# Moving PSUM evictions of the attention stage from ScalarE to VectorE in a fused adaLN, attention and mixture-of-experts kernel

### What is the reference?

```python
qkv = x @ w_in + b_in                      # D = 1024 -> 3 * 1024
q, k, v = jnp.split(qkv, 3, axis=-1)       # 16 heads of 64
attn = jnp.einsum('bhqd,bhkd->bhqk', q, k) / math.sqrt(hd)
attn = jnp.where(causal[None, None], attn, -jnp.inf)
attn = jax.nn.softmax(attn, axis=-1)
out = jnp.einsum('bhqk,bhkd->bhqd', attn, v)
return out.transpose(0, 2, 1, 3).reshape(b, s, d) @ w_out + b_out
```

### Which lines change?

The evictions of Q (times 0.125) and K, 128x512 each, and the scaling of the attention output, 128x64, are instructions of VectorE instead of ScalarE. Place, order in the program and operands stay.

```diff
-                    sca(lambda e, nt=nt, pb=pb, dst0=dst0, scf=(0.125 if part == 0 else 1.0):
-                            e.activation(arena_e[:, dst0 + nt * 512:dst0 + (nt + 1) * 512],
-                                         PS[pb][:, 0:512], Act.Copy, scale=scf),
-                        [(m_ps[pb], 0, 512)],
-                        [(m_e, dst0 + nt * 512, dst0 + (nt + 1) * 512)])
+                    if part == 0:
+                        vec(lambda e, nt=nt, pb=pb, dst0=dst0: e.tensor_scalar_mul(
+                                arena_e[:, dst0 + nt * 512:dst0 + (nt + 1) * 512],
+                                PS[pb][:, 0:512], 0.125),
+                            [(m_ps[pb], 0, 512)],
+                            [(m_e, dst0 + nt * 512, dst0 + (nt + 1) * 512)])
+                    else:
+                        vec(lambda e, nt=nt, pb=pb, dst0=dst0: e.tensor_copy(
+                                arena_e[:, dst0 + nt * 512:dst0 + (nt + 1) * 512],
+                                PS[pb][:, 0:512]),
+                            [(m_ps[pb], 0, 512)],
+                            [(m_e, dst0 + nt * 512, dst0 + (nt + 1) * 512)])
...
                         vec(lambda e, pb=pb: e.reciprocal(smalls[:, 1:2], PS[pb][:, 64:65]),
                             [(m_ps[pb], 64, 65)], [(m_sm, 1, 2)])
-                        sca(lambda e, pb=pb, qt=qt, qb=qb, hh=hh: e.activation(
+                        vec(lambda e, pb=pb, qt=qt, qb=qb, hh=hh: e.tensor_scalar_mul(
                                 arena_d[:, D_AT + (qt * 4 + qb) * 128 + hh * 64:
                                         D_AT + (qt * 4 + qb) * 128 + hh * 64 + 64],
-                                PS[pb][:, 0:64], Act.Copy, scale=smalls[:, 1:2]),
+                                PS[pb][:, 0:64], smalls[:, 1:2]),
```

### What does the profiler show before the change?

The page is one execution under the profiler, slowest core; times in us unless marked ns, Lnnn a source line. Parts: engine busy times, 40 slices in busy tenths (PEclk is TensorE's granted clock), DMA queues, the critical chain, the costliest instruction groups (busy, mean ns, idle before and its releaser), DMA issues.

```text
span 6602.6 us, 80491 instructions; the slowest of 8 cores (6592.9 to 6602.6 us)
## 1 busy us (share of the span) xinstructions
PE 5194.9 (79%) x25690; PEld 2161.6 (33%) x25690; DVE 2550.6 (39%) x6470; ACT 1625.8 (25%) x3246; POOL 112.7 (2%) x142
## 2 busy tenths in 40 slices
PE   2687787773699999999837887777729999999992
PEld 1233333221233333333313333332203333333331
DVE  2322222335444444444432222223454444444442
ACT  1454554320011111111124554552101111111110
POOL 0000000000000000000000000000000000000000
PEclk9856566576899999999956566556859999999996
DMA  6100000321012222122140000004101122221212
GB/s 112 35 6 11 6 6 14 79 63 20 13 27 38 39 39 33 28 37 39 29 134 11 6 6 11 1 15 120 39 1 29 29 39 39 39 31 28 39 20 99
DMA packets 137656, 231.86 MB, mean 35 GB/s; under 512 B 4994, under 2 KB 95234, under 8 KB 136228
## 3 DMA queue, kind: packets, MB, share of 16 engines
q0 software_dynamic: 113888, 142.66, 14.3%
q1 hardware_dynamic: 23364, 84.07, 3.9%
HBM read 335.80 MB, written 33.55 MB: 56 GB/s over the span
## 4 chain that ended last, share of the span: by engine, by line
PE 70%; DVE 11%; issue 7%; ACT 6%; DMA 4%; DVEq 2%; ACTq 0%; SPq 0%; POOL 0%; POOLq 0%
PE ps L301 70%; ACT arena_d L620 2%; ACT arena_d L652 2%; DMA arena_g<-x 1%; DVE moe_tmp L881 1%; DMA arena_a<-wmod 1%; DVE arena_d L888 1%; DVE smalls L650 1%; DVEq L960 1%; DMA arena_g<-xb_scr 1%; DVEq L954 1%; DVE rout L424 1%; DVE brow L574 1%; DMA out<-arena_g 1%; DVE arena_g L923 1%
## 5 line engine op out<-in xcount | busy, mean ns | idle before, releaser
L301 PE MATMUL ps<-arena_b,arena_a 128*128 128x512 bf16 x10240 | 2293.8, 383 | 0.0
L301 PEld LDWEIGHTS ps<-arena_b,arena_a 128*128 128x128 bf16 x10240 | 988.3, 99 | 1227.7 <-issue 97.0
L301 PE MATMUL ps<-arena_a,arena_d 128*128 128x512 bf16 x4608 | 1111.4, 378 | 158.3 <-DVE arena_d L888 120.0
L886 ACT ACTIVATE moe_tmp<-ps 128x512 bf16<-128x512 f32 x576 | 344.1, 597 | 2896.9 <-PE ps L301 2882.3
L910 DVE TENSOR_TENSOR arena_c<-ps,arena_c 128x512 bf16<-128x512 f32 x1088 | 750.8, 691 | 354.8 <-PE ps L301 354.4
L620 ACT ACTIVATE arena_d<-ps,smalls 128x512 bf16<-128x512 f32 (+3 forms) x1280 | 769.7, 625 | 268.8 <-DVE ps L615 129.6
L881 DVE TENSOR_TENSOR moe_tmp<-ps,cb_ring 128x512 bf16<-128x512 f32 x512 | 353.7, 691 | 1109.7 <-PE ps L301 1109.7
L301 PEld LDWEIGHTS ps<-arena_a,arena_d 128*128 128x128 bf16 x4608 | 379.9, 96 | 866.4 <-issue 556.1
L301 PE MATMUL ps<-arena_e 64*128 64x512 bf16 (+3 forms) x1280 | 649.5, 546 | 12.8 <-DVE smalls L596 12.5
L301 PE MATMUL ps<-arena_d 128*128 128x65 bf16 x4352 | 480.6, 237 | 214.4 <-ACT arena_d L620 207.7
L301 PEld LDWEIGHTS ps<-arena_d 128*128 128x128 bf16 x4352 | 287.8, 118 | 676.1 <-issue 661.5
(11 more groups left out here) (129 smaller groups left out, 2227.3 us busy)
## 6 DMA issues: line engine op xcount, KB each, us to landing
arena_a<-w POOLq DMA_DIRECT2D x96, 1024.0 KB, 9.9
arena_g<-x SPq DMA_DIRECT2D x64, 512.0 KB, 4.4
xb_scr<-arena_g SPq DMA_DIRECT2D x32, 512.0 KB, 3.1
arena_g<-xb_scr SPq DMA_DIRECT2D x32, 512.0 KB, 3.4
out<-arena_g SPq DMA_DIRECT2D x32, 512.0 KB, 2.8
arena_a<-wmod POOLq DMA_DIRECT2D x8, 1536.0 KB, 16.7
arena_a<-w_in_re POOLq DMA_DIRECT2D x16, 768.0 KB, 8.7
arena_a<-ws POOLq DMA_DIRECT2D x12, 1024.0 KB, 18.7
```

The source lines that it names most:

```text
L301: e.matmul(o, l, rr, start=st, stop=sp, skip_group_check=sk),
L886: sca(lambda e, t1=t1, p1b=p1b: e.activation(t1, PS[p1b][:, 0:512], Act.Silu), [(m_ps[p1b], 0, 512)], [(m_mt, tsl * 512, (tsl + 1) * 512)])
```

### How long did it take before?

| | before |
|---|---|
| times of the runs, slowest core | 6604.16 and 7073.84 us, median 6839.0 us |
| the profiled execution: time / span | 6604.16 us / 6602.6 us |
| spans of the 8 cores | 6592.9 to 6602.6 us, mean granted clock 0.816 to 0.818 |
| TensorE matmuls busy | 5194.9 us (79%) |
| VectorE busy | 2550.6 us (39%), 6470 instructions |
| ScalarE busy | 1625.8 us (25%), 3246 instructions |
| chain that ended last | PE 70%, DVE 11%, issue 7%, ACT 6%, DMA 4% |

### What was expected?

TensorE was taken as the limit inside a query block, standing still between blocks; gains of 108 and 26 us less 2 us gave 132 us off 6604 us, so 6472 us, range 6425 to 6545 us.

### Faster or slower?

Faster: a run takes 1.6% less time than it did.

| | before | after |
|---|---|---|
| fastest run, slowest core | 6603.35 us | 6488.27 us |
| median of all runs | 6691.71 us (12 runs) | 6597.46 us (13 runs) |
| ratio | 1 | 0.9838, 95% interval 0.9810 to 0.9866 |

The change makes the kernel 1.6% faster, about 107 us (6604 x 0.0162); the fastest runs differ by 115 us.

What follows compares the result with a forecast made beforehand.

Steps and rivals of the forecast that it cites:

- Where the time would be won: At 96 block ends inside a head, the next exponent needs only its scores: 96 x 1.13 = 108 us gained.
- The step that failed: At 16 changes of head and 16 ends of a pair, 0.8 us gained each, 26 us.
- the scaling at about 0.2 us: In VectorE's chain at a block's end, four scalings of about 0.2 us each, beside four reciprocals of 0.165 us.
- the 2 us: Q and K evictions hide under the projection's matmuls; only each pair's last shows, costing 16 x 0.1 = 2 us.
- The clock: TensorE's granted clock in the attention was taken as unchanged.
- The way to the other side: VectorE's self-waits and slower evictions hold back PSUM and masks, 0.3 us net at 128 ends: 6640 us; slower 0.04.

### Why was the prediction right and wrong?

**The main cause.** The kernel became 1.6% faster (ratio 0.9838, interval 0.9810 to 0.9866) because at 96 of the 128 ends of a query block the next block's exponents no longer stand in ScalarE's queue behind four reciprocals and four scalings that take turns through one cell. At one of them the time from one product with V to the next fell from 2.71 to 1.58 us, 96 x 1.13 = 108 us, and TensorE's idle time before the products with V fell by 108.6 us over the run (214.4 to 105.8 us). The two attention stages together went from 1989.5 to 1879.2 us on the same core.

**Where the time would be won: right.** The prediction took the start of the next block's exponent as the wait that ends last, and 1.13 us for each of 96 ends inside a head. With only the scaling moved the stages took 1878.5 us, and with it moved at those 96 ends alone 1878.8 us, so this term carries the whole gain of the attention. With the reciprocals in four cells and the scaling left on ScalarE, the same gap shrank to the same 1.58 us: the alternation was the cost, and moving the work was one way round it. The Trainium skill (Trainium Architecture — The Big Picture, in its section on the NeuronCore) says that each engine has its own instruction stream and that engines synchronize only through semaphores. The trace agrees: before, ScalarE's scaling at 714.51 starts once VectorE's reciprocal of 714.25 is done. The exponents, whose scores were begun at 712.87, stood behind that scaling and started at 714.72.

**The step that failed: 0.8 us at each of the 16 changes of head and 16 ends of a pair, 26 us.** The prediction expected a gain there although VectorE's own work follows. It measured nothing: TensorE's idle time there was 60.0 us before and 60.0 us after in front of the transposes, 12.5 and 12.8 us in front of the scores that wait for a head's shift, and the kernel with the scalings of these 32 ends left on ScalarE was as fast in the attention (1878.8 against 1878.5 us). There what comes next is not an exponent that can pass by, but VectorE's own copy, mask or cast, which stands behind the chain on either engine. So the length of the chain itself counts, and it did not shrink. A change of head before, timeline of core 5 (L650 is the reciprocal, L596 the copy):

```profile
812.60 0.17 DVE L650 RECIPROCAL smalls<-ps 128x1 f32<-128x1 f32 x1 [0.51 <-ACT arena_d L652]
813.28 0.17 DVE L650 RECIPROCAL smalls<-ps 128x1 f32<-128x1 f32 x1 [0.51 <-ACT arena_d L652]
813.38 0.16 DVE L596 COPY smalls<-ps 128x1 f32<-128x1 f32 x1
```

A change of head after, timeline of core 5 (L657 is the reciprocal, L659 the scaling, L603 the copy, L622 the mask):

```profile
779.81 0.17 DVE L657 RECIPROCAL smalls<-ps 128x1 f32<-128x1 f32 x1
780.09 0.28 DVE L659 TENSOR_SCALAR arena_d<-ps,smalls 128x64 bf16<-128x64 f32 x1
780.47 0.17 DVE L657 RECIPROCAL smalls<-ps 128x1 f32<-128x1 f32 x1
780.75 0.28 DVE L659 TENSOR_SCALAR arena_d<-ps,smalls 128x64 bf16<-128x64 f32 x1
780.95 0.15 DVE L603 COPY smalls<-ps 128x1 f32<-128x1 f32 x1
781.02 0.50 DVE L622 TENSOR_TENSOR ps<-ps,mask_t 128x128 f32<-128x128 f32 x2
...
781.47 1.53 ACT L627 ACTIVATE arena_d<-ps,smalls 128x512 bf16<-128x512 f32 x3 [2.37 <-DVE ps L622]
```

One step, reciprocal to reciprocal, is 0.66 us (779.81 to 780.47), where the shared chain stepped at 0.68 us (812.60 to 813.28 before). From one product with V to the next, a change of head took 2.79 us before and 2.85 us after, the means of all 16. With the four reciprocals written to four cells and the scaling left on ScalarE, which shortens the chain, it took 1.99 us, and TensorE's idle time fell by about 0.93 us at each of these 32 places.

**Under that step: the scaling at about 0.2 us.** It was estimated from VectorE's 0.225 us for an addition of the same shape and measured 0.284 us, and each hand-over from VectorE to itself costs another 0.1 us (a reciprocal of 0.17 us at 780.47, its scaling at 780.75). A chain of four steps was taken as 4 x (0.165 + 0.2) = 1.5 us and takes 4 x 0.66 = 2.6 us, no shorter in effect than the 4 x 0.68 = 2.7 us of the shared one.
**Q and K: right that they hide, the 2 us too small to see in the time.** The prediction let the slower eviction show once for each pair, 16 x 0.1 us. With these evictions alone moved, the stages took 1989.7 us against 1989.5 us, and TensorE's idle time in front of V's projection rose from 23.8 to 25.1 us. The eviction did cost 692 ns in place of 598 ns. By the Trainium skill (VectorE: DVE Perf Modes, in its section on why PSUM operands drop a tier) fp32 operands in PSUM hold VectorE to its slowest mode. The trace agrees: the plain copy from PSUM takes 692 ns, no less than the 691 ns that a VectorE instruction with two tensor inputs, one of them in PSUM, takes for 128x512 in the profile before.

**The clock: right.** The granted clock in the attention stages was taken as unchanged and was 0.62 to 0.64, as a mean of a stage, in all kernels. TensorE's busy time there stayed (1577.3 and 1574.8 us), and the gain of the stages is idle time.

**The forecast as a whole.** The sum was 132 us (2.0%), the ratio gives 107 us; 6604.16 x 0.9838 = 6497 us against the forecast of 6472 us. The fastest runs differ by 115 us. The attention alone, where all of the 132 us were to come from, gave 110 us: the 108 us of the 96 ends came, the 26 us of the other 32 ends did not, and the 9 us won outside the attention were in no term, so the closeness of 25 us missing to 26 us is partly luck. The way to the other side, VectorE's waits on itself holding back the product with V, did not come about. The profile puts 7.3 and 0.5 us of TensorE's idle time over the run down to VectorE's scaling and reciprocal, but the time from product to product at the 96 ends (mean 1.53 us) is no longer than with four cells and the scaling on ScalarE (mean 1.59 us).

### What carries over to other kernels?

When two engines take turns through one small buffer, first count what stands in their queues behind the exchange: in this kernel only what waited there for nothing else gained when the exchange moved to one engine. Where the next work was on the engine that received the chain, nothing was won, as the chain's own step did not get shorter (0.66 against 0.68 us). Writing the four reciprocals to four cells, with the scaling left on ScalarE, won more here (133 us) than moving the scaling did (116 us), because it shortened the chain and so also paid at the 32 places where other work of VectorE follows.

### What was not expected of the hardware?

Two instructions of VectorE that depend on each other and wait on its own semaphore leave about 0.1 us between them (a reciprocal of 0.17 us at 780.47, its scaling at 780.75), so four pairs on one engine took as long as four pairs shared by two engines: 0.66 against 0.68 us a step. ScalarE's scaling shows 0.31 us when it runs alone and 0.72 us for three in a row (with four cells), so its price in a queue, by an estimate from these two, is (0.72 - 0.31) / 2 = 0.2 us. And 128 evictions of 0.6 to 0.7 us each moved between engines with no effect on the two attention stages that could be measured (1989.7 against 1989.5 us).
